# Loading a chunk's attention operands right behind its own stores

**Profile.** One profiled execution on the slowest core, in us unless ns is written; L12 is line 12 of the kernel. 1 busy time (PEld: TensorE's weight loads), 2 busy tenths in 40 slices (PEclk: granted clock), 3 DMA queues, 4 the chain that ended last, 5 costly groups with the idle time before them and its releaser, 6 DMA issues. The chain is left out here.

```text
span 1813.9 us, 31995 instructions
## 1 busy us (share of the span) xinstructions
PE 1646.2 (91%) x11424; PEld 769.4 (42%) x11424; DVE 1353.0 (75%) x2834; ACT 1133.3 (62%) x2403; POOL 420.8 (23%) x484
## 2 busy tenths in 40 slices
PE   5999999999949957999999999879999999995995
PEld 2433333333249933333333333333333333332995
DVE  7899978999153348999798995389997989945333
ACT  5365777677836634655767668536557676785564
POOL 6112101101117715103101010151031110100673
PEclk9999999999959969999999999899999999997897
DMA  4410023300011135100202000151002020000113
GB/s 149 100 33 2 2 54 85 86 9 2 2 42 46 47 100 159 42 2 2 54 2 54 3 2 1 57 159 41 1 3 53 2 54 3 2 2 32 42 47 89
DMA packets 56571, 75.48 MB, mean 42 GB/s; under 512 B 10175, under 2 KB 47364, under 8 KB 55296
## 3 DMA queue, kind: packets, MB, share of 16 engines
q1 hardware_dynamic: 50272, 61.94, 12.9%
q0 software_dynamic: 4992, 9.40, 2.0%
q10 hardware_dynamic: 1152, 2.10, 0.3%
HBM read 52.86 MB, written 21.46 MB: 41 GB/s over the span
## 5 line engine op out<-in xcount | busy, mean ns | idle before, releaser
L816 ACT ACTIVATE probs<-ps 128x512 f32<-128x512 f32 (+3 forms) x1920 | 878.5, 543 | 455.5 <-PE ps L956 453.8
L658 DVE TENSOR_REDUCE mpart<-ps 128x1 f32<-128x512 f32 (+3 forms) x1680 | 1013.2, 665 | 111.0 <-PE ps L906 58.5
L903 PE MATMUL ps<-ka,qa 96*128 96x512 bf16 (+3 forms) x1920 | 641.1, 351 | 27.8 <-DMA ka<-ksplit 23.6
L956 PE MATMUL ps<-qa,ka 96*128 96x512 bf16 (+3 forms) x1920 | 599.3, 348 | 0.9 <-DMA qa<-guard 0.3
L969 PE MATMUL ps<-probs,vv 128*9 128x512 f32 (+3 forms) x3840 | 440.6, 531 | 14.1 <-POOL probs L765 7.4
L765 POOL TENSOR_SCALAR_AFFINE_SELECT probs<-probs 128x512 f32<-128x512 f32 x192 | 122.2, 637 | 1158.9 <-ACT probs L816 1158.7
L903 PEld LDWEIGHTS ps<-ka,qa 96*128 96x128 bf16 x1920 | 186.8, 98 | 453.3 <-DVE mpart L658 317.0
L956 PEld LDWEIGHTS ps<-qa,ka 96*128 96x128 bf16 x1920 | 180.5, 98 | 177.3 <-ACT probs L816 68.0
L1298 DVE TENSOR_TENSOR probs<-probs,ps 112x512 f32<-112x512 f32 x78 | 53.6, 688 | 144.3 <-ACT probs L1257 126.3
L1211 PE MATMUL ps<-hT,probs 128*112 128x128 f32 x1248 | 156.1, 280 | 1.7 <-ACT hT L1234 1.7
L906 PE MATMUL ps<-mask_rows,identb 128*128 128x128 bf16 x768 | 152.1, 223 | 0.0
(11 more groups left out here) (185 smaller groups left out, 929.8 us busy)
## 6 DMA issues: line engine op xcount, KB each, us to landing
qa<-qsplit SPq DMA_DIRECT2D x72, 96.0 KB
ka<-ksplit SPq DMA_DIRECT2D x72, 96.0 KB
qa<-qsplit SPq DMA_DIRECT2D x18, 384.0 KB
ka<-ksplit SPq DMA_DIRECT2D x18, 384.0 KB
probs<-rope SPq DMA_DIRECT2D x12, 512.0 KB, 6.8
qsplit<-arena SPq DMA_DIRECT2D x6, 384.0 KB, 3.2
ksplit<-arena SPq DMA_DIRECT2D x6, 384.0 KB, 2.8
tokens<-arena SPq DMA_DIRECT2D x2, 1040.0 KB, 3.9
```

Source lines behind the costliest of these rows:

```text
L658: dve.tensor_reduce(mpart[:, j % MD, h0:h0 + some, qt, kc], ps[:, bank, 0:some * w].rearrange("p (h w) -> p h w", h=some), axis=AX.X, op=A ...
L816: act.activation(probs[:, s % 2, h, 0:n], ps[:, u % SB, 0:n], ACT.Exp, scale=SCALE).then_inc(probs_ready, 1)
L903: ins = pe.matmul(dst, qa[0:KROWS, b, h0 + k, tile * 128:(tile + 1) * 128], ka[0:KROWS, b, h0 + k, kc * CH:kc * CH + n], start=True, stop= ...
L956: pe.matmul(dst, ka[0:KROWS, b, h, kt * 128:(kt + 1) * 128], qa[0:KROWS, b, h, c * CH + q0:(c + 1) * CH], start=True, stop=True).then_inc( ...
```

**Timings so far.**

- time, median of 3 (lowest, highest): 1812.77 us (1812.3, 1813.7)
- profiled execution, its span: 1815.6 us, 1813.9 us
- TensorE busy: 1646.2 us (91%)
- VectorE busy: 1353.0 us (75%)
- ScalarE busy: 1133.3 us (62%)
- GpSimd busy: 420.8 us (23%)
- busy share of the 16 DMA engines, 38 to 44, 44 to 50, 50 to 56 us: 0.88, 0.98, 0.90
- granted TensorE clock in the same stretches, share of full speed: 0.75, 0.50, 0.90

**Reference program.**

```python
x = x + 0.5 * _L0_ffn_ref(_layernorm(x), ...)     # attention, then top 2 of 8 experts
x = x + _L0_attn_ref(_layernorm(x), ...)
x = x + 0.5 * _L0_ffn_ref(_layernorm(x), ...)

# the attention of each
q, k = _rope(proj(Wq)), _rope(proj(Wk)); v = proj(Wv)
att = jnp.einsum('bhqd,bhkd->bhqk', q, k) / scale
att = jax.nn.softmax(jnp.where(causal, att, -jnp.inf), axis=-1)
y = jnp.einsum('bhqk,bhkd->bhqd', att, v)
```

**Change tried.** SyncE issues the six loads of chunk `c` (head group 0) right after the three stores of the same chunk, behind a wait until those stores have landed. Before, it issued them after the stores of chunk `c + 1`. The loads of the last chunk stay where they were, behind the guard transfer of the third event chunk.

```diff
                     sp.dma_start(ksplit[3:5, :, cols].rearrange("l p t -> p l t"),
                                  parts(2 * c + 1)[:, 0:2, :]).then_inc(parts_stored[(2 * c + 1) % PB], 16)
-                    if c:
-                        load_first(c - 1)
+                    if c < NC - 1:
+                        load_first(c)
```

**Effect.** The kernel needs nearly the same time, 0.25% more.

| | before | with the change |
|---|---|---|
| time, median of 31 (lowest, highest) | 1812.37 us (1810.22, 1815.48) | 1817.16 us (1811.07, 1822.52) |
| ratio to before, 95% interval | | 1.0025 [1.0019, 1.0031] |
| profiled execution, its span | 1815.6 us, 1813.9 us | 1819.39 us, 1817.6 us |

What follows compares the result with a forecast made beforehand. It took SyncE's queue, where TensorE waits for keys and guard rows, to bound each layer's attention opening. First score 1.5 to 2 us later, less VectorE's 0.5 us: net +1.2 us a layer, +3.7 in all, 1816.5 us, range 1808 to 1823.

Steps and rivals of the forecast that it cites:

- the held-up guard: SyncE's queue, each layer's opening: landing waits and chunk 3's stores come first, so the guard store leaves at 57 to 58 us, not 56.62.
- Loads of chunk 0 at 35.7 instead of 38.27 us: SyncE's queue: chunk 0's last store, issued at 32.09 us, lands mostly after 3.2 us, so its loads go out sooner.
- First row maximum at 44.4 us, 1.2 us sooner: TensorE, first layer: the 8.50 us wait for keys shrinks by up to 2.5 us, but the value copy also limits the start.
- the ring of buffers: The value copy stands behind an activation awaiting the store of chunk 1's query parts, which now goes out behind six loads.
- Queue times 44, 47, 52 and 55.5 us: SyncE's queue: issue times of loads 1, stores 2, loads 2 and stores 3, with landing stops of 3 to 5 us.
- guard at 57 to 58 us: SyncE's queue: the guard store, which left at 56.62 us when ready, leaves later, with about 1 MB of stores just ahead.
- The guard's round trip through DRAM, 5.85 us before, longer by about 1 us: Guard store and load before the first score: the 5.85 us trip grows by about 1 us, with about 1 MB of stores ahead.
- First score 1.5 to 2 us later: TensorE, each layer: the first score matmul, at 62.47 us before in the first layer, comes later through the delayed guard rows.
- VectorE wins back 0.5 us a layer because it has no backlog: VectorE at the first scores: idle by then, without a backlog of row maxima, it wins back 0.5 us.
- The other side, 1805 us if the guard leaves with its data: Stores land in under 3 us, guard store leaves 2.5 us sooner per layer: 1805 us; chance of over 0.2% faster 0.24.

**Why the prediction was right.**

The forecast was 1816.5 us, slower, through a guard round trip held up in SyncE's queue; the kernel took 1817.16 us, ratio 1.0025 [1.0019, 1.0031]. The direction and the held-up guard are right. That the sum came out so close is partly luck, since two of its terms erred in opposite directions: the first scores were forecast 4.5 to 6 us later over the three layers and came 2.06 us later, and the stretch behind them was forecast 1.5 us shorter and came out 4.11 us longer, through a half-rate clock for which the prediction had no term.

**The main cause.** The change makes SyncE's queue stop for the landing of chunks 1 and 2 and puts chunk 3's stores right ahead of the guard transfer (12 KB to DRAM and back), on which every layer's first scores wait. Over the three layers the guard store left 4.8 us later after its data were ready, and it took 3.4 us more from its issue to that of the load; TensorE then stood idle for 2.26, 1.87 and 3.24 us and came back to a clock at half rate, which cost another 4.1 us up to the first copy of sums (ScalarE's copy of the first chunk's probabilities times values). These are sums over one profile of each kernel. Against that stand 6.0 us won by starting the row maxima early. With chunk 0 alone loaded early and the two later waits left out, the kernel took 1807.31 us (0.9973 [0.9963, 0.9982]); with the two later waits alone, 1815.81 us (1.0017 [1.0008, 1.0026]). With the whole change but the guard transfer on ScalarE's queue it took 1808.13 us. That isolates the place: the same stores and first loads, only a guard that needn't queue behind them.

**Loads of chunk 0 at 35.7 instead of 38.27 us.** They went out at 35.18 us. Right.

**First row maximum at 44.4 us, 1.2 us sooner.** It came at 43.09 us, 2.5 us sooner, and in the other layers 1.8 and 1.6 us sooner by the distance from the layer's first store. The reading that the copy of values would be the new limit was right (it is the releaser of that matmul now). The step that failed is the one that delayed this copy by the ring of buffers, in which ScalarE may overwrite a buffer only once its store has landed: the store of chunk 1's query parts, issued at 37.63 us, had landed before ScalarE needed its buffer at 41.88 us (such stores landed after 4.2 us at most, and what released ScalarE there was GpSimd), and the copy ended at 42.99 us against 42.84 us before, a shift that the whole opening has. The gain of this step was undersized: 6.0 us over three layers instead of 3.6.

**Queue times 44, 47, 52 and 55.5 us for the loads of chunk 1, the stores and loads of chunk 2 and the stores of chunk 3; guard at 57 to 58 us.** Measured 42.94, 46.51, 51.28, 53.73 and 55.43 us. The pauses were as sized (3 to 5 us from a store to its landing); the loads and stores came 0.5 to 1.8 us early and the guard 1.6 to 2.6 us, the first six loads having gone out in 2.4 us from 35.18 us on. The guard left earlier than at 56.62 us in the first layer, but its data were ready at 53.73 us, so it was held up all the same, by 1.70, 0.86 and 2.36 us.

**The guard's round trip through DRAM, 5.85 us before, longer by about 1 us.** From the issue of the guard store to the first score it took 6.13 us in the first layer (5.85 before), 6.58 in the second and 6.44 in the third (5.38 in both before). Right in size, except in the first layer.

**First score 1.5 to 2 us later.** By the distance from each layer's first store it came 1.05 us sooner, 1.09 us later and 2.02 us later: 2.1 us in all instead of about 5. This term was oversized, since the early start gave more than was counted (6.0 us instead of 3.6).

**VectorE wins back 0.5 us a layer because it has no backlog.** This step had the wrong sign. VectorE did come in idle, but over the 4 us from the first score on TensorE ran at a granted clock of 0.50 to 0.58 of full speed and couldn't feed it: the stretch from the first score to the first copy of sums took 0.87, 1.17 and 2.07 us longer. The prediction had no term for the clock. With ten matmuls whose results nothing uses put in front of the guard wait, the clock stayed at 1.00, the stretch took as long as before, and the kernel took 1812.93 us (1.0008 [0.9998, 1.0018]). So at full clock the missing backlog won nothing back either.

**The other side, 1805 us if the guard leaves with its data.** That is what happened once the guard was freed: 1807.31 us with chunk 0 alone loaded early and 1808.13 us with the guard on ScalarE's queue. The mechanism and roughly its price were right, but with the change the stores took 2.6 to 4.8 us to land, and the queue passes that delay on twice more.

**What to carry to other kernels.**

A wait in a queue's program is paid by everything issued after it, not by the transfer that needs it: count what the latest small transfer on the path, here the 12 KB of guard rows, will find ahead of it. A reordering that makes one operand early and another late should be split; here the first chunk alone was a gain of 5 us, and the other two more than undid it. And where TensorE comes to wait in a stretch where it didn't before, look at the granted clock behind the wait: here it cost 0.4 to 0.6 of the wait itself on top, 4.1 us for 7.4 us of waiting.

**What the runs showed that was not expected.**

Short waits were followed by the lower clock. TensorE's waits for the first guard rows of 1.77, 1.87, 2.22, 2.26 and 3.24 us, in three of these kernels, were each followed by the lower of the clock's two levels, a granted clock of 0.50 to 0.60 of full speed over the next 4 us, for long enough to lose 0.8 to 2.1 us up to the first copy of sums. Waits of 0.46 to 1.07 us were not: the granted clock behind them was 1.00, and that stretch took 21.0 us in the first layer and 20.7 us in the second and third, as before.

The two halves of the change don't add up. By the ratios, chunk 0 alone loaded early gives -0.27% and chunks 1 and 2 alone +0.17%, together -0.10%; the whole is +0.25%. The first two are uncertain by 0.1%, the last by 0.06%. The early row maxima bring the guard data to the queue before the queue is free, so the gain of one half is spent in the wait that the other half makes: the guard store waited 0.1 us before, 1.1 us with the later half alone and 4.9 us with both, summed over the layers.
